# A transformer block on one core: the first quad's rope sums on GpSimd, a reordered start, one pair's sums in another PSUM bank, and the last down-projection in two token halves

### What does this kernel compute?

```python
attn_in = adaln(x, cond, ln1..., g1..., b1...)
x = attn(attn_in, attn_in, sa_wq, sa_wkv, sa_wo, sa_bo) + x
cross_in = adaln(x, cond, ln1..., g1..., b1...)
ctx_n = ln(context, ca_lnc_w, ca_lnc_b)
x = attn(cross_in, ctx_n, ca_wq, ca_wkv, ca_wo, ca_bo) + x
ffn_in = adaln(x, cond, ln2..., g2..., b2...)
h = gelu(ffn_in @ ff_w1 + ff_b1)
x = h @ ff_w2 + ff_b2 + x
# attn: q, k, v = projections; q, k = rope(q), rope(k)
#       softmax(q k^T / 8) v, joined over the heads, @ wo + bo
# adaln: ln(x) * (1 + c @ gw + gb) + (c @ bw + bb)
```

### What was edited?

Job 0's sums move from VectorE to GpSimd, and job 1 gets its own product buffer (`tmp_of`, in the still unused half of `probs`). The copies' semaphore is split by pair. Job 2's projection writes to other banks and stands ahead of `modulate(2)`; `modulate(3)` moves between the first pair's maxima; `project(3)` moves behind the third norm. Norm statistics are cut into two functions so that other work can stand between them; the first sequence's bias goes into period 0 on GpSimd, and the second sequence's low parts go from GpSimd to VectorE. Pair 60's sums lie in bank 4; in pair 61's period the statistics come behind `low_o`; the feed-forward weights are split elsewhere: w1 by ScalarE in period 60 and by VectorE in 62, w2 in 62 by both. Results are added and stored by halves of a sequence, and the last sequence's last three `down` blocks run for the first two token tiles, then for the last two.

```diff
+        def tmp_of(j):
+            return probs[:, 2:4, :, :] if j == 1 else tmp
+
         def eo_of(j):
...
         def sum_ps(g):
-            return ps[:, 6 if g == PAIRS - 1 else 0, :]
+            return ps[:, {PAIRS - 1: 6, PAIRS - 4: 4}.get(g, 0), :]
...
         def job_ps(j, e):
-            return ps[:, 3 + e, :]
+            return ps[:, (0, 2)[e] if j == 2 else 3 + e, :]
         def hid_ps(f):
...
         bias_in = {at[0] + 3: n for n, at in norm_at.items() if n >= NB and at[1] is not None and order[n][0] == X}
-        bias_in.update({1: 1, 5: 2, 7: 3})
+        bias_in.update({0: 0, 1: 1, 5: 2, 7: 3})
...
                         sp.wait_ge(scored, 4 * (g - 4) + 4)
-                    sp.dma_start(raw_qk[:, g % 4, k, :], eo_of(j)[64 * a:64 * a + 64, :, :]).then_inc(landed, 16)
+                    sp.dma_start(raw_qk[:, g % 4, k, :], eo_of(j)[64 * a:64 * a + 64, :, :]).then_inc(landed[a], 16)
             def land_max(g):
...
             for b in range(NB):
-                sp.wait_ge(y_added, b + 1)
-                sp.dma_start(out_d[b].rearrange("(t p) d -> p t d", p=128), x[:, b, :, :]).then_inc(stored, 16)
-            sp.wait_ge(stored, 16 * NB)
+                for r in range(2):
+                    sp.wait_ge(y_added, 2 * b + r + 1)
+                    sp.dma_start(out_d[b, 256 * r:256 * r + 256].rearrange("(t p) d -> p t d", p=128),
+                                 x[:, b, 2 * r:2 * r + 2, :]).then_inc(stored, 16)
+            sp.wait_ge(stored, 32 * NB)
...
         def _(pool):
...
             def rotate(j):
                 pool.wait_ge(roped, 2 * j + 2)
-                pool.wait_ge(landed, 32 * j)
+                if j == 0:
+                    pool.wait_ge(rope_turned, 1)
+                else:
+                    pool.wait_ge(landed[0], 16 * j)
+                    pool.wait_ge(landed[1], 16 * j)
                 pool.tensor_tensor(eo[:, 0, :], tmp[:, 0, 0, :], tmp[:, 1, 1, :], ALU.subtract).then_inc(rotated, 1)
...
             def add_bias(n):
...
                 sublayer = sum(1 for kind, _, _ in order[:n] if kind == X) // NB
+                pool.wait_ge(rows_in, 16)
                 pool.wait_ge(ln_rows, TT * (n + 1))
...
             low_weights(pool, 0, 2)
-            pool.wait_ge(rows_in, 16)
-            add_bias(0)
-            norm_split(pool, 1, 0)
-            norm_split(pool, 1, 1)
+            rotate(0)
+            pool.wait_ge(ln_split, 4)
+            low_weights(pool, 0, 3)
             refine_rstd(pool, 2)
             rotate(2)
-            low_weights(pool, 0, 3)
             norm_split(pool, 2, 0)
...
             def high_qk(g):
-                act.wait_ge(landed, 32 * (2 * (g // 2) + 2))
+                act.wait_ge(landed[g % 2], 16 * (2 * (g // 2) + 2))
                 if g >= 2:
...
                     guess_rstd(stats_in[p])
+                if p == PAIRS - 2:
+                    for c in range(4):
+                        split_ffw(1, c)
                 if p in turned_in:
...
                     keep_v(v_in[p], 1)
-                if p in (PAIRS - 3, PAIRS - 2):
+                if p == PAIRS - 4:
                     for c in range(4):
-                        split_ffw(p - PAIRS + 3, c)
+                        split_ffw(0, c)
...
             keep_v(0, 1)
+            high_qk(0)
             guess_rstd(2)
-            high_qk(0)
             high_qk(1)
...
                     pe.wait_ge(ln_scaled, r + 1)
-                elif n == 2 and r == 1:
-                    pe.wait_ge(maxed, 4)
+                elif n == 2:
+                    pe.wait_ge(*((roped, 6), (maxed, 4))[r])
                 out = ln_ps(n, r)
...
                 for e in range(2):
-                    if 0 < j < 4:
+                    if j in (1, 3):
                         pe.wait_ge(roped, 2 * (j - 1) + e + 1)
...
             def score(g, kt):
...
                     pe.wait_ge(ada_step, 2 * ADA_STEPS)
+                    pe.wait_ge(roped, 6)
                 if g == 0 and kt == 1:
...
                 if g == 0 and i == 0:
-                    pe.wait_ge(roped, 6)
+                    pe.wait_ge(roped, 4)
                     pe.wait_ge(v_kept, 1)
...
                     side_free(p - 1, i)
+                    if i == 0 and p == PAIRS - 2:
+                        pe.wait_ge(o_low, PAIRS - 3)
                     if g == 1 and i == 1:
...
             def total(g):
                 pe.wait_ge(added, 3 * g + 3)
-                if is_pair(g + 1):
+                if g == PAIRS - 4:
+                    pe.wait_ge(maxed, 4 * (g + 2) + 3)
+                elif is_pair(g + 1):
                     pe.wait_ge(exped, 4 * (g + 1) + 3)
...
             project_v(0, 1)
+            project(2)
             modulate(2)
-            project(2)
             peak(0, 0)
             peak(0, 1)
+            modulate(3)
             peak(0, 2)
             peak(0, 3)
-            modulate(3)
-            project(3)
             norm(2, 0)
             norm(2, 1)
+            project(3)
             for p in range(PAIRS):
...
-                def down(f):
+                def down(f, tokens=range(TT)):
                     if f == 0 and b > 0:
-                        pe.wait_ge(y_added, b)
+                        pe.wait_ge(y_added, 2 * b)
                     pe.wait_ge(hid_split, 8 * b + f + 1)
-                    for tt in range(TT):
+                    for tt in tokens:
                         out = ps[:, 4 + tt // 2, tt % 2 * D:(tt % 2 + 1) * D]
...
                                            stop=(f == FT - 1 and n == 2), skip_group_check=True)
-                    mm.then_inc(y_step, 1)
+                    if len(tokens) == TT:
+                        mm.then_inc(y_step, 1)
+                    elif f == FT - 1:
+                        mm.then_inc(y_half, 1)
                 def blocks(first, last):
...
                     blocks(3, FT)
+                elif b < NB - 1:
+                    blocks(0, FT)
                 else:
-                    blocks(0, FT)
+
+                    blocks(0, FT - 3)
+                    for tokens in (range(2), range(2, TT)):
+                        for f in range(FT - 3, FT):
+                            down(f, tokens)
...
                     dve.bn_stats(stats[:, tt, :], src[:, tt, :]).then_inc(ln_step, 1)
+
+            def norm_means(n):
                 dve.wait_ge(ln_step, STATS * n + TT)
...
                     dve.wait_ge(rope_kept, 1)
-                elif e == 0:
+                elif j > 1 and e == 0:
                     dve.wait_ge(rotated, 2 * j)
-                dve.tensor_tensor(tmp[:, e, :, :], job_ps(j, e).unsqueeze(1).broadcast_to([128, 2, N]), rope[:, :, :],
+                dve.tensor_tensor(tmp_of(j)[:, e, :, :], job_ps(j, e).unsqueeze(1).broadcast_to([128, 2, N]), rope[:, :, :],
                                   ALU.mult).then_inc(roped, 1)
...
             def turn(j):
                 dve.wait_ge(roped, 2 * j + 2)
-                dve.tensor_tensor(eo_of(j)[:, 0, :], tmp[:, 0, 0, :], tmp[:, 1, 1, :], ALU.subtract)\
-                   .then_inc(rotated, 1)
-                dve.tensor_tensor(eo_of(j)[:, 1, :], tmp[:, 0, 1, :], tmp[:, 1, 0, :], ALU.add).then_inc(rotated, 1)
+                dve.wait_ge(rotated, 2 * j)
+                t = tmp_of(j)
+                dve.tensor_tensor(eo_of(j)[:, 0, :], t[:, 0, 0, :], t[:, 1, 1, :], ALU.subtract).then_inc(rotated, 1)
+                dve.tensor_tensor(eo_of(j)[:, 1, :], t[:, 0, 1, :], t[:, 1, 0, :], ALU.add).then_inc(rotated, 1)
             def add_out(u, r):
...
                     normalise(p - 1)
-                if p in stats_in:
+                if p in stats_in and p != PAIRS - 3:
                     norm_stats(stats_in[p])
+                    norm_means(stats_in[p])
                 if is_pair(p - 1):
                     low_o(p - 1)
+                if p == PAIRS - 3:
+                    norm_stats(stats_in[p])
+                    norm_means(stats_in[p])
+                if p == PAIRS - 2:
+                    for c in range(4):
+                        split_ffw(0, c)
                 if is_pair(p + 2) and p not in stats_in:
...
                     add_out(u - 1, 1)
-                if p in (PAIRS - 3, PAIRS - 2):
+                if p == PAIRS - 2:
                     for c in range(4):
-                        split_ffw(p - PAIRS + 3, c)
+                        split_ffw(1, c)
             norm_stats(0)
+            norm_means(0)
             refine_rstd(dve, 0)
...
             norm_split(dve, 0, 1)
+            norm_means(1)
             low_weights(dve, 0, 0)
...
             rotate(0, 1)
-            turn(0)
             rotate(1, 0)
...
             turn(1)
+            norm_split(dve, 1, 0)
+            norm_split(dve, 1, 1)
             norm_stats(2)
...
             rotate(2, 1)
+            norm_means(2)
             for i in range(TT):
...
             def add_y(b):
                 dve.wait_ge(biased, 2 * NB + b + 1)
```

(16 more changed lines are left out.)

### What did one profiled run look like?

One profiled execution on the slowest core, in us unless ns is written; L12 is line 12 of the kernel. 1 busy time (PEld: TensorE's weight loads), 2 busy tenths in 40 slices (PEclk: granted clock), 3 DMA queues, 4 the chain that ended last, 5 costly groups with the idle time before them and its releaser, 6 DMA issues.

```text
span 1116.3 us, 18288 instructions
## 1 busy us (share of the span) xinstructions
PE 1095.8 (98%) x6904; PEld 784.4 (70%) x6904; DVE 852.1 (76%) x1019; ACT 636.8 (57%) x895; POOL 779.4 (70%) x503
## 2 busy tenths in 40 slices
PE   8799999999999999999999999999999999989998
PEld 7567666677666776666776667776666776756997
DVE  5787887877787777888888777777877777777444
ACT  5475565665566555577665555555555545776521
POOL 3498887787778767789799766767777667765210
PEclk9899999999999999999999999999999999999999
DMA  5222121311231111211121112211131111300001
GB/s 169 80 51 68 28 53 39 90 30 30 53 77 38 39 38 21 72 39 39 29 63 38 39 39 55 56 24 35 38 72 39 38 30 30 114 1 1 20 19 38
DMA packets 59542, 52.31 MB, mean 47 GB/s; under 512 B 22976, under 2 KB 42432, under 8 KB 59200
## 3 DMA queue, kind: packets, MB, share of 16 engines
q1 hardware_dynamic: 57568, 49.57, 18.5%
q10 hardware_dynamic: 1888, 1.59, 0.5%
HBM read 15.22 MB, written 2.10 MB: 16 GB/s over the span
## 4 chain that ended last, share of the span: by engine, by line
PE 91%; DVE 3%; ACT 2%; DMA 2%; issue 1%; SPq 0%; POOL 0%; ACTq 0%; DVEq 0%; POOLq 0%
PE ps L855 18%; PE ps L701 12%; PE ps L702 11%; PE ps L703 11%; PE ps L800 6%; PE ps L843 6%; PE ps L833 5%; PE ps L806 5%; PE ps L802 5%; PE ps L804 5%; PE ps L946 4%; PE ps L717 1%; DMA x<-x_dram 1%; DVE lo L1055 0%; DVE tmp L1064 0%
## 5 line engine op out<-in xcount | busy, mean ns | idle before, releaser
L539 ACT ACTIVATE probs<-ps 128x1024 f32<-128x1024 f32 x256 | 262.5, 1027 | 203.2 <-PE ps L806 178.8
L1037 DVE TENSOR_REDUCE neg_max<-ps 128x2 f32<-128x1024 f32 x256 | 301.6, 1225 | 78.4 <-PE ps L833 78.4
L414 POOL TENSOR_TENSOR acc<-acc,probs 128x1024 f32<-128x1024 f32 x128 | 307.0, 2398 | 18.7 <-POOL acc L409 0.4
L855 PE MATMUL ps<-probs,v 128*64 128x512 f32 x1024 | 230.7, 592 | 0.0
L409 POOL TENSOR_TENSOR acc<-probs 128x1024 f32<-128x1024 f32 x64 | 153.1, 2392 | 74.8 <-ACT probs L539 74.8
L855 PEld LDWEIGHTS ps<-probs,v 128*64 128x64 f32 x1024 | 73.6, 137 | 145.7 <-issue 145.7
L419 POOL TENSOR_TENSOR eo<-tmp 128x512 f32<-128x512 f32 x62 | 87.6, 1413 | 111.8 <-DVE tmp L1064 111.5
L1064 DVE TENSOR_TENSOR tmp<-ps,rope 128x1024 f32<-128x1024 f32 x128 | 150.5, 1211 | 3.9 <-PE ps L703 3.2
L800 PE MATMUL ps<-max_rows,pick 64*128 64x512 f32 x512 | 109.6, 420 | 4.3 <-DVE o_lo L1051 2.7
L833 PE MATMUL ps<-hi 64*128 64x512 f32 x512 | 105.1, 401 | 5.2 <-ACT hi L553 2.9
L701 PE MATMUL ps<-xn_hi,w_hi 128*128 128x512 f32 x256 | 107.3, 419 | 2.1 <-DVE xn_lo L289 1.1
(11 more groups left out here) (117 smaller groups left out, 2248.9 us busy)
## 6 DMA issues: line engine op xcount, KB each, us to landing
lo<-eo SPq DMA_DIRECT2D x126, 256.0 KB, 3.2
w_raw<-pack_dram SPq DMA_DIRECT2D x16, 192.0 KB, 3.8
x<-x_dram SPq DMA_DIRECT2D x4, 512.0 KB, 7.4
w_raw<-pack_dram SPq DMA_DIRECT2D x8, 256.0 KB, 3.9
max_rows<-neg_max SPq DMA_DIRECT2D x128, 2.0 KB, 2.0
w_raw<-w_dram SPq DMA_DIRECT2D x2, 1024.0 KB, 5.4
out<-x SPq DMA_DIRECT2D x4, 512.0 KB, 2.9
ctx_in<-ctx_dram SPq DMA_DIRECT2D x4, 384.0 KB, 4.0
```

Of the source, the lines that this page charges most:

```text
L414: pool.tensor_tensor(acc[:, g % 2, :, :], acc[:, g % 2, :, :], probs[:, i, :, :], ALU.add).then_inc(added, 1)
L539: act.activation(probs[:, i, :, :], score_ps(i), ACT.Exp, scale=SCALE).then_inc(exped, 1)
L855: mm = pe.matmul(av_ps[DH * h:DH * h + DH, :], v[:, u % 2, kt, c:c + DH], probs[:, kt, h, :], start=(kt == 0), stop=(kt == TT - 1))
L1037: dve.tensor_reduce(neg_max[:, g % 2, :, i], peak_ps(i), AX.X, ALU.max, negate=True).then_inc(maxed, 1)
```

### How fast was the old version?

| | |
|---|---|
| time, median of 3 runs | 1118.23 us (1118.04 to 1118.33) |
| the profiled execution's own time | 1118.14 us |
| its span | 1116.3 us |
| busy share: TensorE (PE), VectorE (DVE), ScalarE (ACT), GpSimd (POOL) | 98%, 76%, 57%, 70% |
| PE's share of the chain that ended last | 91% |
| mean granted clock of PE | 0.993 |
| first score matmul of pair 0 starts | 46.71 us |
| first score matmul of pair 1 starts | 60.49 us |
| store of a sequence's result, issue to landing | 2.9 us |

### Faster or slower?

Run time stayed within half a per cent, down by 0.24%.

| | before | after |
|---|---|---|
| time, median of ten runs | 1118.16 us (1117.27 to 1119.16) | 1114.92 us (1114.03 to 1118.88) |
| ratio, 95% interval | | 0.9976 (0.9966 to 0.9986) |
| the profiled execution's own time, its span | 1118.14 us, 1116.3 us | 1118.88 us, 1117.1 us |
| first score matmul of pair 0 | 46.71 us | 43.23 us |
| first score matmul of pair 1 | 60.49 us | 55.28 us |

The change saves 0.24%, about 2.7 us by the ratio (the medians differ by 3.2 us); about 7.2 us were forecast, and the time lies 0.4 us above the range. The profiled execution is the longest of the ten, so what it shows was looked at in a second execution of the same kernel too (first experiment).

A forecast was written before the change was run, and what follows sets the result against it. TensorE, busy 98% of the span, was taken as the bound, with only its idle stretches and low clock to win back: 5.4 + 1.2 + 0.9 = 7.5 us, less some loss, giving 1111.0 us, range 1108.0 to 1114.5.

The forecast's parts named there:

- the start wins 5.4 us up to the score of pair 1: Start: first score near 42.5 instead of 46.7, 4.2 us, plus 1.2 us of short waits in the first period.
- these 5.4 us last to the end: Start's 5.4 us counted whole in the sum of 7.5 us, less some loss where GpSimd turns job 2 later.
- the wait of the score of pair 61 for the low part of pair 60's output (low_o) shrinks by 1.2 us: Pairs 60 to 62: of the 2.73 us wait behind the statistics, only about 1.2 us come back through the turned order.
- the weights' splitting may be left out of the sum because it only moves: Pairs 60 to 62: ScalarE's weight splitting moves without becoming less, so nothing was added for it.
- adding and storing by halves wins 0.9 us at the end: End: about 0.6 us of the 1.23 us addition stays behind the last matmul, store half as large; 0.9 us in all.
- The rival: Start: GpSimd's longer queue delays project(3), which runs wholly at the low clock, ending near 1120.5 us; chance of slower 0.03.

The follow-up runs named there:

- first experiment: The changed kernel executed once more, unaltered, with one profiled execution: 1116.36 us.

### Why was the prediction wrong?

The cause of the small gain: two of VectorE's subtractions behind the start, and four at the feed-forward weights, now fall beside GpSimd instructions that read SBUF, and stand still while those run. In period 0 the low parts of pairs 1 and 2 took 3.38 and 3.43 us (2.51 and 1.40 before; 1.2 each without GpSimd beside them). VectorE's queue fell behind, and TensorE waited 1.54 and 1.70 us for it. With both subtractions taken out of GpSimd's way the kernel took 1112.21 us (0.9943 of the kernel before on its chip), and with the four at the weights as well 1110.87 (0.9930), against 1114.92 (0.9976) for the change as it was made. The last of these is 8.0 us below the kernel before on that chip, a little more than had been forecast for the change. Moving the low part of pair 1 takes its own 1.2 us out of the full queue too, so not all of its 1.35 us there is blocking.

The Trainium skill, "SBUF — State Buffer", section "Who interferes with whom", states that a VectorE instruction with two SBUF inputs contends with a GpSimd instruction that reads SBUF, and that the ports the two share are an exclusive lock, where the order of issue decides which of them blocks. The trace agrees: by this rule the low part of pair 2, 0.03 us behind the bias addition (57.77 to 60.16 us), would by estimate end about 1.2 us after it, at 61.4; it ended at 61.23. GpSimd's next sum then took 2.24 us instead of 1.28. With GpSimd's addition held back by one wait until the low part was done, the low part took 1.21 us.

The prediction, step by step:

- That the start wins 5.4 us up to the score of pair 1: right in the whole. Job 1's sums ended at 25.58 us (forecast 25.8), the maxima at 36.87 (37), and the score of pair 1 was 5.2 us earlier. The parts came out 3.5 us at the first score (4.2 forecast; it began at 43.23 instead of 42.5) and 1.7 in the first period (1.2). In a second execution the clock rose sooner, the first score began at 42.04 and the score of pair 1 was 6.4 us earlier.
- That these 5.4 us last to the end: wrong, and this is the step that failed. It counted the waits that would go in the first period and not the work that the change puts there: the first sequence's bias addition of 2.39 us on GpSimd. With all else of the change kept and the start undone, the ratio to before was 0.9997; with the start it is 0.9976: 2.3 us net instead of 5.4. Nor was VectorE seen to be full there: it has no idle time from 45.33 to 64.64 us after the change, and had none from 52.04 to 67.26 before it. From the first score to the end of pair 0's sums (the start of the logarithm that follows them) the kernel before took 20.06 us, the change 23.61 and 22.01 in two executions, of which only the first has a stretch at 1.2 GHz there, and the kernel with both low parts out of GpSimd's way 18.72. With these two freed the start is worth 6.0 us net (ratio 0.9943 against 0.9997). In every profile with the new start another 0.9 to 1.8 us of the lead go between the sums of pair 0 and of pair 60, against 0.3 with the start undone; what takes them stays open.
- That the wait of the score of pair 61 for the low part of pair 60's output (low_o) shrinks by 1.2 us: right, 2.73 us fell to 1.55, since the score kept its wait although the bank is another. From pair 60's to pair 61's logarithm the profiles have 13.64 us before and 11.88 after; the low-clock stretch that followed the long wait went too (granted clock at 990 to 996 us 0.72 before, 1.00 after). About 0.3 us of that is no gain: pair 60's sums themselves come that much later, as they now wait for pair 62's maxima.
- That the weights' splitting may be left out of the sum because it only moves: wrong. Its place decided: VectorE's subtractions for w2 went from 2.49 to 8.64 us, TensorE waited 1.27 us behind them, and from pair 61's to pair 63's logarithm the profiles have 19.89 us before and 21.53 after, which eats nearly all of the 1.76 us won ahead of it. Freed on top of the two low parts, the place was worth 1.3 us by the medians (1112.21 to 1110.87; five runs each, with intervals that overlap) and 1.2 us in the profiles (21.55 to 20.34 on this way); freed alone, its gain was lost in a spread of 3.5 us.
- That adding and storing by halves wins 0.9 us at the end: right in kind, too small. From the last matmul's end to the end of the span the profiles have 4.6 us before and 3.3 after, 1.3 us: the addition fell from 1.23 to 0.69 us, and the median store from 2.9 to 2.2. Where the clock fell behind the wait of 1.27 us, most of that was lost again: from pair 63's logarithm to the end of the span 99.3 us passed before, 99.2 in the profiled execution of the change, and 98.0 in the six profiles of the altered kernels without that stretch.
- The rival, that GpSimd's longer queue delays the second quad and the third normalisation: not what happened. Job 2's sums began at 34.49 us instead of 34.14, and the first score still began 3.5 us earlier; GpSimd was not late, it stood in VectorE's way.

What was measured is about 2.3 us for the start and 0.3 for the rest (0.0021 and 0.0003 of the time, together the 0.0024 of the change). The rest alone can't be told from nothing (interval 0.9988 to 1.0006).

### What carries over to other kernels?

When work moves to GpSimd, or an instruction moves beside it, look at every VectorE instruction with two SBUF operands that will then run at the same time: it may cost its own time plus that of GpSimd's instruction (here 3.43 us instead of 1.21), and the profile books it all as busy. A form that takes longer in one place than in another is the sign. A gain at the start counts only as far as the next queue that is full; follow it past the first two or three stages. Where two waits stand one behind the other, taking away either alone may not show in the median (here 0.9 and 1.0 us by the ratios, within the intervals, and 3.7 us for both), so try both before a theory is dropped, and time the stretch itself in the profile.

### What was not expected of the hardware?

- Four subtractions of 0.62 us each became 8.64 us in all beside GpSimd: they took 1.41, 1.77, 2.86 and 2.84 us, the last two longer than one of GpSimd's instructions of 2.6 to 2.7 us beside them.
- TensorE's clock fell to 1.2 GHz behind waits of 1.3 to 1.7 us in some executions and not in others: in one execution of the change at 63 and at 1019 us, in the next at 1016 us only. With both low parts out of GpSimd's way a wait of 1.27 us still stood at 1012 us, and no low stretch followed it (granted clock 1.00 from 1012 to 1018 us). The ten runs of the change spread over 4.9 us; with the two waits behind the start gone, five runs spread over 1.3 us.
